# Feature products of single samples in quarters of the matmul array, two batches of 16 groups per tile

### What is the reference?

```python
e = jnp.stack([tbl_t[ids[:, t]] for t in range(26)], axis=1)     # [2048, 26, 128]
sd = jnp.einsum('bfd,bd->bf', e, dense)
ss = jnp.einsum('bfd,bgd->bfg', e, e)
z  = jnp.concatenate([dense, sd, ss[:, iu, ju]], axis=1)          # iu, ju: upper triangle
h  = jnp.concatenate([z, dense], axis=1)
h  = jnp.maximum(h @ W_top1 + b_top1, 0.0)
h  = jnp.maximum(h @ W_top2 + b_top2, 0.0)
y  = h @ W_top3
```

### What does the change do?

A group's four samples become four matmuls of 27 weight columns by 26 columns, each in a quarter of the array's columns, in place of two matmuls of 54 by 52. A batch has 16 groups, so a tile has two batches and they stand together in slot 0. `gram` loses its factor of two, and holds one raw table at the start in place of three. Copies and stores follow the new layout.

```diff
-BATCH = 8
+BATCH = 16
-PAIR = 2
-HALF = P // 2
-USED = HALF + PAIR * FIELDS
+QUARTER = P // QUAD
+USED = P - QUARTER + FIELDS
 def batches_at(m):
-    return {0: (0, 1), 2: (2, 3)}.get(m, ())
+    return range(BATCHES) if m == 0 else ()
-        gram = sb("gram", [P, 2, PAIR, COLS, GROUPS])
+        gram = sb("gram", [P, 2, COLS, GROUPS])
-                    (gram[:, :, :, :, :].rearrange("p b i g q -> p (b i g q)"), 3)) for k in range(count)]
+                    (gram[:, :, :, :].rearrange("p b g q -> p (b g q)"), 1)) for k in range(count)]
@@ store
-                    sp.dma_start(cells[i], gram[at:at + FIELDS, T % 2, i % PAIR, :, :])\
+                    sp.dma_start(cells[i], gram[QUARTER * i:QUARTER * i + FIELDS, T % 2, :, :])\
@@ copy_products, on VectorE and on ScalarE
-                if m < 2 and T >= 2:
+                if T >= 2:
-                    gram[0:USED, T % 2, :, :, m * BATCH:(m + 1) * BATCH].rearrange("p i g k -> p k (i g)"),
-                    product[m % 2][0:USED, 0:BATCH * PAIR * COLS].rearrange("p (k c) -> p k c", k=BATCH))\
+                    gram[0:USED, T % 2, :, m * BATCH:(m + 1) * BATCH].rearrange("p g k -> p k g"),
+                    product[m % 2][0:USED, 0:BATCH * COLS].rearrange("p (k g) -> p k g", k=BATCH))\
@@ multiply
-                    for half in range(QUAD // PAIR):
-                        first = half * PAIR
-                        last = nc.tensor.matmul(product[m % 2][half * HALF:half * HALF + PAIR * FIELDS,
-                                                               k * PAIR * COLS:(k + 1) * PAIR * COLS],
-                                                eT[:, T % ET_RING, q, first:first + PAIR, :].rearrange("p i f -> p (i f)"),
-                                                eT[:, T % ET_RING, q, first:first + PAIR, 1:FIELDS],
-                                                start=True, stop=True, tile_position=(0, half * HALF))
+                    for i in range(QUAD):
+                        last = nc.tensor.matmul(product[m % 2][QUARTER * i:QUARTER * i + FIELDS,
+                                                               k * COLS:(k + 1) * COLS],
+                                                eT[:, T % ET_RING, q, i, :], eT[:, T % ET_RING, q, i, 1:FIELDS],
+                                                start=True, stop=True, tile_position=(0, QUARTER * i))
```

More of the change, by code:

```diff
@@ L284, in store @@
                 for i in range(QUAD if T < TILES - 1 else QUAD // 2):
-                    at = HALF * (i // PAIR) + FIELDS * (i % PAIR)
-                    sp.dma_start(cells[i], gram[at:at + FIELDS, T % 2, i % PAIR, :, :])\
+                    sp.dma_start(cells[i], gram[QUARTER * i:QUARTER * i + FIELDS, T % 2, :, :])\
                       .then_inc(gram_stored[T % 2], 16)
@@ L511, in finish_products @@
                 for i in range(QUAD // 2, QUAD):
-                    at = HALF * (i // PAIR) + FIELDS * (i % PAIR)
-                    act.dma_start(cells[i], gram[at:at + FIELDS, T % 2, i % PAIR, :, :])\
+                    act.dma_start(cells[i], gram[QUARTER * i:QUARTER * i + FIELDS, T % 2, :, :])\
                        .then_inc(gram_stored[T % 2], 16)
```

### Where does the old version spend its time?

The page is one execution under the profiler, slowest core; times in us unless marked ns, Lnnn a source line. Parts: engine busy times, 40 slices in busy tenths (PEclk is TensorE's granted clock), DMA queues, the critical chain, the costliest instruction groups (busy, mean ns, idle before and its releaser), DMA issues.

```text
span 376.2 us, 10477 instructions
## 1 busy us (share of the span) xinstructions
PE 338.0 (90%) x4312; PEld 325.8 (87%) x4312; DVE 225.4 (60%) x705; ACT 152.3 (40%) x228; POOL 260.7 (69%) x279
## 2 busy tenths in 40 slices
PE   2767699899999999999999999989999999996966
PEld 1655599799999899999999999989988999985956
DVE  1989958465755766664756575564756585731212
ACT  2254465326363534445453626344443524331200
POOL 5777777777777777777777777777777777776000
PEclk9999999999999999999999999999999999998788
DMA  7999797645535555565545454555453452424120
GB/s 182 213 223 233 184 217 134 124 102 108 119 96 118 129 102 118 103 121 122 117 101 114 107 127 92 115 117 117 111 107 101 95 116 82 102 64 98 23 47 1
DMA packets 75924, 44.22 MB, mean 118 GB/s; under 512 B 53298, under 2 KB 69794, under 8 KB 75878
## 3 DMA queue, kind: packets, MB, share of 16 engines
q1 hardware_dynamic: 65528, 25.44, 34.0%
q0 software_dynamic: 8704, 17.84, 19.9%
q10 hardware_dynamic: 1646, 0.29, 0.5%
HBM read 37.78 MB, written 5.76 MB: 116 GB/s over the span
## 4 chain that ended last, share of the span: by engine, by line
PE 61%; DMA 12%; POOL 11%; DVE 6%; issue 5%; SPq 2%; ACT 1%; POOLq 0%; DVEq 0%; ACTq 0%
PE chosen_ps L565 12%; PE chosen_ps L567 12%; POOL rows L368 11%; PE product L596 11%; PE layer_ps L618 10%; PE turned L578 7%; PE layer_ps L624 6%; DMA rows<-in_tbl,ids 5%; DMA eT<-in_tbl 4%; DVE onehot L389 4%; PE layer_ps L613 3%; DMA pairs<-gram_dram 2%; DVE table_lo L395 1%; PE layer_ps L629 1%; SPq L286 1%
## 5 line engine op out<-in xcount | busy, mean ns | idle before, releaser
L368 POOL DMA_INDIRECT rows<-in_tbl,ids x272 | 259.9, 956 | 84.4 <-issue 77.4
L389 DVE TENSOR_SCALAR onehot<-ids_spread,row_of 128x256 fp32r<-128x256 int32 x576 | 180.7, 380 | 15.4 <-PE chosen_ps L567 14.6
L565 PE MATMUL chosen_ps<-onehot,table_hi 125*128 125x256 f32 x576 | 152.9, 301 | 16.1 <-DVE onehot L389 16.1
L567 PE MATMUL chosen_ps<-onehot,table_lo 125*128 125x256 f32 x576 | 143.9, 285 | 0.0
L565 PEld LDWEIGHTS chosen_ps<-onehot,table_hi 125*128 125x128 f32 x576 | 110.8, 192 | 19.8 <-issue 10.3
L567 PEld LDWEIGHTS chosen_ps<-onehot,table_lo 125*128 125x128 f32 x576 | 111.1, 193 | 0.0
L471 ACT COPY eT<-turned 128x512 f32<-128x512 f32 (+1 forms) x80 | 51.5, 643 | 74.8 <-PE turned L578 66.8
L500 ACT COPY gram<-product 118x416 f32<-118x416 f32 x58 | 50.0, 912 | 60.2 <-PE product L596 53.5
L418 DVE TENSOR_SCALAR h1T<-layer_ps,b 128x128 f32<-128x128 f32 x64 | 22.4, 351 | 77.6 <-PE layer_ps L618 76.1
L481 ACT COPY eT<-chosen_ps 128x256 f32<-128x256 f32 x72 | 46.0, 639 | 43.6 <-PE chosen_ps L567 43.6
L596 PE MATMUL product<-eT 128*54 128x52 f32 x2048 | 59.6, 218 | 1.8 <-ACT eT L489 1.3
(11 more groups left out here) (20 smaller groups left out, 49.4 us busy)
## 6 DMA issues: line engine op xcount, KB each, us to landing
ids_spread<-in_ids_rows SPq DMA_DIRECT2D x72, 128.0 KB
gram_dram<-gram SPq DMA_DIRECT2D x62, 87.8 KB
rows<-in_tbl,ids POOLq DMA_INDIRECT x272
eT<-in_tbl SPq DMA_DIRECT2D x6, 448.0 KB
pairs<-gram_dram SPq DMA_DIRECT2D x31, 58.5 KB
gram<-in_tbl SPq DMA_DIRECT2D x3, 448.0 KB
xT<-in_xT SPq DMA_DIRECT2D x8, 128.0 KB, 5.6
w1p<-in_W_top SPq DMA_DIRECT2D x1, 702.0 KB
```

The lines of the kernel that those rows point to most:

```text
L368: nc.gpsimd.indirect_dma_start(out=rows[:, at % ROWS_RING, :], out_offset=None, in_=tables[TABLE_OF[f]], in_offset=bass.IndirectOffsetOnAx ...
L389: made = nc.vector.tensor_scalar(onehot[:, at % PARTS_RING, j, :], ids_spread[:, i % IDS_RING, :], row_of[:, c:c + 1], None, ALU.is_equal)
L565: nc.tensor.matmul(chosen_ps[i % 2][:, 0:UNIT], table_hi[0:CP, k, c, :], hot, start=(c == 0), stop=False)
L567: last = nc.tensor.matmul(chosen_ps[i % 2][:, 0:UNIT], table_lo[0:CP, k, c, :], hot, start=False, stop=(c == CELLS - 1))
```

### How fast was the old version?

| what | before |
|---|---|
| median of three runs | 378.99 us |
| profiled execution: its time / its span | 378.06 / 376.2 us |
| TensorE matmuls busy | 338.0 us (90%), 4312 records |
| VectorE busy | 225.4 us (60%) |
| ScalarE busy | 152.3 us (40%) |
| GpSimd busy | 260.7 us (69%) |
| granted TensorE clock, mean | 0.982 |
| chain that ended last, by engine | PE 61%, DMA 12%, POOL 11%, DVE 6%, issue 5% |

### Faster or slower?

The edit cost 13.6% of the run time.

The changed kernel took 429.62 us, the median of four runs (428.21 to 435.78), against 378.98 us before (378.31 to 379.76): a ratio of 1.136, with a 95% interval of 1.131 to 1.141. It is 50.6 us slower.

The account below looks back on a forecast made before the run. It took TensorE to bound the steady part: 2048 samples at 30 ns, 61 us against 52 to 56 us, so 5 to 9 us more, three quarters on the chain, plus about 1 us for tables: about +8 us, 387 us, range 375 to 430.

Parts of the forecast that it names:

- the price of a record: TensorE's product matmuls: a sample in quarters takes 22 + 8 = 30 ns, so 2048 samples take 61 us.
- starts in couples: TensorE's product records start 10 ns apart, then 40 ns; read as only neighbouring matmuls overlapping, so no fourfold overlap in quarters.
- the case that the prediction named for a faster end: TensorE's products: four quarters overlap fully, a record takes about 11 ns, 4096 take 45 us; kernel near 371 us.
- Three quarters of 5 to 9 us: TensorE's products: 5 to 9 us more for the quartered samples, three quarters of it on the chain.
- 1 us for the tables: At the start, tables 7 and 8 must wait for a raw buffer: about 1 us more.
- The prediction's rival: TensorE's products: records average no closer than 25 to 27 ns at any width; some 52 us more, about 428 us; a third.
- The copies of the products halved: ScalarE's copies, 50.0 us, are off the chain; halving them, about 25 us less, buys nearly nothing.
- the chain's share of three quarters: TensorE's products: three quarters of their added 5 to 9 us was taken to fall on the chain.

### Why was the prediction wrong?

**The size was off, and the direction was luck.** It forecast 387 us, 8 us slower than before; the changed kernel took 429.6 us, 50.6 us slower, at the very edge of the range of 375 to 430 us. It expected a loss because it took a sample in quarters for dearer than it is; the loss came from something that its sum did not have.

**The main cause is the supply of TensorE's code**, which the prediction never counted. Its sum had 61 us for the products: 2048 samples at a price each, and nothing between the records of a burst. The products held 110.2 us. One sample per matmul doubles the product instructions, and two batches of 16 groups put 512 of them in a row. TensorE works off 256 instructions of this kind in little over 1 us, and in a burst the next 16 KB of code started to come 3.5 to 3.8 us after the block before. In the profiled execution it stood still in 20 gaps over 1 us, 56.1 us in all, every one at the same place modulo 256 in its stream of instructions and ending 1.3 to 1.6 us after 16 KB of code had landed. Three runs bear it out. With the same quartered records in batches of 8, one in each of four slots, the kernel took 388.4 us and the gaps were 13.3 us. With four times the columns in each matmul, and the same number of instructions in the same order, it took 428.4 us: most of the array's extra work fitted into the idle time, and the gaps fell to 17.2 us. With two samples to a matmul, where 256 instructions last about 3.6 us, all batches in a row took 376.9 us, the same as the kernel before measured beside it. The Trainium skill, "Runtime: NRT & Kernel Launch", section "Instruction fetch mechanics", says that the code memory is refilled in blocks of 16 KiB or 256 instructions, and that crossing a boundary is mostly hidden. The trace agrees on the block; on the second point the measurement decides, with 1.8 to 5.0 us of idle time at 20 of the changed kernel's boundaries.

**The second part of the loss is the clock.** With the long gaps the granted clock fell to 1.2 GHz, and within the span it was there for 82.4 us against 13.7 us before; the selection records took 12.7 us more. With the idle time mostly filled by extra columns the clock was granted at 0.988 and the selection was back at 155.3 us. So this part hangs on TensorE's idle time.

**The step that also failed: the price of a record.** The prediction saw starts in couples (10 ns, then 40 ns), took it that two matmuls overlap at most, and put 30 ns on a sample in quarters, 61 us for all. In batches without a stop a record took 8.7 ns, so 17.4 ns a sample; over all distances under 0.1 us it was 9.5 ns with the batches spread over four slots, and these distances made 37.8 us there, less than the 52.9 us of the 2048 double records of the kernel before. Quarters do overlap better than halves; the case that the prediction named for a faster end (11 ns a record, 371 us) had the array right. By the array alone the change would have pointed to a faster kernel. The Trainium skill, "TensorE: Matmul & The Clock Gate", section "Back-to-back issue gap", gives for a single matmul on its own an issue floor of about 25 ns at 1 to 64 columns. The measured 8.7 ns, with neighbours in different quarters, lie far under it, and the measurement decides.

**Three figures were loose.** For a record of 128 columns the sum took 107 ns where the trace before has 111 ns. Three quarters of 5 to 9 us and 1 us for the tables are 5 to 8 us, and the forecast took the upper end. The rival's 52 us on top of 379 us are 431 us, not 428 us.

**The prediction's rival came out at the right time for the wrong reason.** It said that records come no closer than 25 to 27 ns, whatever their width, and that the kernel ends near 428 us. Spread over all, 110.2 us / 4096 is indeed 26.9 ns. But that mean is made of distances of about 10 ns and of stops of microseconds, and it moved to 16.6 ns when the same records were spread over four slots (67.9 us / 4096). A mean over a burst does not tell a floor from a stop.

**What held.** The copies of the products halved (ScalarE's from 50.0 to 25.7 us) and bought nothing that shows: before, TensorE had not waited for them. TensorE bounds the steady part, and more tightly than the chain's share of three quarters suggested: its products took 51.4 us more and the selection 12.7 us more, and only 6.4 us of that came back on its other lines. The 1 us set down for raw tables that wait for a buffer did not come: the first product started at 44.65 us, against 45.55 us before.

**What stays open.** Pauses of 0.1 to 1 us inside the quartered bursts (11.7 us in the changed kernel, 26.8 us with the second batch moved to slot 4) lie with few exceptions away from block boundaries, and no run tells their cause. With the quarters in the places of the kernel before, where the four runs took 379.9 to 393.2 us, these pauses were 15.2 us and the gaps 10.3 us, more than the cheaper record gives back. Why a block of code takes 3.5 to 3.8 us is not shown either. That an array record is cheaper while the kernel with such records gained nothing was measured; a placement that gains was not found.

### What carries over to other kernels?

Count instructions beside columns: an engine that gets through 256 instructions in less than the 3.5 to 3.8 us in which the next block of code came here can stand still in a long burst, and the profile calls it "issue". Splitting matmuls to spare columns paid in none of the four placements tried: in long bursts the kernel lost 50.6 us, and with short bursts between longer matmuls it still lost 7 to 12 us. When a group shows a large idle time with "issue" as its releaser, look at whether the gaps lie a constant number of instructions apart, and test it by making each instruction do more: if the gaps shrink and the time stays, that speaks for the code.

### What did the runs show of the hardware?

- Product records of 27 weight columns by 26 columns, in four quarters in turn, started 8.7 ns apart in a batch without a stop (9.5 ns over all distances under 0.1 us with the batches spread); 54 by 52 in two halves took 25.3 ns, and 27 by 104 in quarters 22 ns.
- Code came to TensorE in packets of 16 KB. Ahead of the changed kernel's stops one took 0.9 to 1.5 us, and where two stops follow each other the next started 3.5 to 3.8 us later; in no run did two start less than 3.3 us apart. The engine went on 1.1 to 1.6 us after the packet had landed.
- In the changed kernel and the six other variants each of the 53 gaps over 1 us inside products (by the starts of loads and matmuls) lay at the same count modulo 256, and TensorE went on from number 256 k + 193 when just k packets of code had landed.
- After a stop of 4.7 us the granted clock was 0.50 (1.2 GHz) through the next 128 records, and these came 14.0 ns apart (2.00 us without the 0.22 us of the last one, over 127) and not 8.7 ns.
- A selection record lay 135 ns from the next at the higher clock level and 227 ns at the lower one.
